# Attention of a graph network: visit joints loaded in another encoding, some small VectorE operations merged or moved

## What was changed

Four things, all in `attend`, with the tables that `visit_tables` writes once for them.

- The joints come from DRAM as 0 or minus BIG (`joint`), and a second table (`taken`, one row of 4 values per visit) holds them as 1 or 0. The conversion in each turn goes; one small load per turn is added (7 in place of 6), and one store in `visit_tables`.
- `run` and `top` are halves of one tile `maxima`, so that their two ends lie side by side, and `ends` is made by one product.
- The carries are scanned straight into `around`, which has a half for each parity of turn. The copies through `last` and out of `carry` go; the one into column 0 stays.
- minus BIG is added to the exponent of the shrink factor before ScalarE's Exp, so the Exp gives 0 where the node isn't shared. VectorE's step after the Exp goes, TensorE and SyncE wait on other semaphores (`shrink_up`, `keep_in`), and a copy of `taken` into `shrink` is put ahead of `diff`.

```diff
@@ -432,6 +432,8 @@
         same0 = sb("same0", [P, NC])
         whole = sb("whole", [P, NC])
         alike = sb("alike", [P, NC])
+        taken = sb("taken", [P, NC, H])
+        joint = sb("joint", [P, NC])
         local_t = sb("local_t", [P, V])
         src_t = sb("src_t", [P, V], I32)
         bcast = ps("bcast", [P, 2, CH])
@@ -473,8 +475,9 @@
                 sp.dma_start(M.apart.rearrange("(c p h) e -> h p c e", p=P, h=H)[h], same[:, :, :]).then_inc(stored, 16)
             sp.dma_start(by_visit(M.alike), alike[:, :].unsqueeze(2), allow_slow_non_contiguous=True).then_inc(stored, 16)
             sp.dma_start(by_visit(M.whole), whole[:, :].unsqueeze(2), allow_slow_non_contiguous=True).then_inc(stored, 16)
-            sp.dma_start(by_visit(M.goes_on), same0[:, :].unsqueeze(2), allow_slow_non_contiguous=True).then_inc(stored, 16)
-            sp.wait_ge(stored, 32 + (8 + H) * 16)
+            sp.dma_start(by_visit(M.joint), joint[:, :].unsqueeze(2), allow_slow_non_contiguous=True).then_inc(stored, 16)
+            sp.dma_start(M.taken.rearrange("(c p) h -> p c h", p=P), taken[:, :, :]).then_inc(stored, 16)
+            sp.wait_ge(stored, 32 + (9 + H) * 16)
 
         @block.tensor
         def _(pe):
@@ -561,6 +564,8 @@
             dve.wait_ge(prevs, 16)
             link.run(dve.tensor_tensor(same[:, :, :], dst_f[:, :, :], prev_f[:, :, :], ALU.is_equal))
             link.run(dve.tensor_copy(same0[:, :], same[:, :, 0]))
+            dve.tensor_scalar(taken[:, :, :], same0[:, :].unsqueeze(2).broadcast_to([P, NC, H]), 1.0, None, ALU.mult)
+            dve.tensor_scalar(joint[:, :], same0[:, :], -1.0, BIG, ALU.add, ALU.mult)
             link.run(dve.tensor_scalar(same[:, :, :], same[:, :, :], -1.0, BIG, ALU.add, ALU.mult))
             dve.tensor_reduce(alike[:, :], same[:, :, 1:P], AX.X, ALU.min)
             dve.tensor_reduce(whole[:, :], same[:, :, :], AX.X, ALU.min).then_inc(cols, 1)
@@ -1009,7 +1014,7 @@
 
 
     NI = S.NI
-    TABLES = 6
+    TABLES = 7
     with ExitStack() as ctx:
         sb, ps, sem = allocators(nc, ctx, f"attend{layer}", M.context)
         G = sb("G", [P, 2, U, ROW])
@@ -1021,18 +1026,17 @@
         apart = sb("apart", [R, 2, P + 1])
         whole = sb("whole", [H, 2, U])
         alike = sb("alike", [H, 2, U])
-        goes_on = sb("goes_on", [H, 2, U + 1])
+        joint = sb("joint", [H, 2, U + 1])
+        taken = sb("taken", [1, 2, H])
         lists = sb("lists", [2, S.V], I32)
         tile_r, block_r = lists[0:1, :], lists[1:2, :]
         er = sb("er", [P, R])
-        run = sb("run", [R, P])
-        top = sb("top", [R, P])
+        maxima = sb("maxima", [R, 2 * P])
+        run, top = maxima[:, 0:P], maxima[:, P:2 * P]
         ends = sb("ends", [R, 2, U])
-        last = sb("last", [H, 1])
-        carry = sb("carry", [H, U + 1])
         back = sb("back", [H, U + 1])
-        around = sb("around", [H, 2, U])
-        through = sb("through", [H, 2, U])
+        around = sb("around", [H, 2, 2, U + 1])
+        through = sb("through", [H, U])
         spread = sb("spread", [R, 2, U])
         start = sb("start", [R, 2])
         low = sb("low", [P, R])
@@ -1055,9 +1059,9 @@
         index_up, tables_up = ([sem(f"{n}{p}") for p in range(2)] for n in ("index_up", "tables_up"))
         gathered = [sem.lasting(f"gathered{p}") for p in range(2)]
         (tiles_up, hotT_up, hot_up, el_turned, er_up, ends_up, ends_in, around_up, start_in, top_up, top_turned,
-         diff_up, weights_up, shrink_up, shrunk_up, keep_in, keep_up, weighed, summed, added, linked) = (sem(n) for n in (
+         diff_up, weights_up, shrink_up, keep_in, keep_up, weighed, summed, added, linked) = (sem(n) for n in (
              "tiles_up", "hotT_up", "hot_up", "el_turned", "er_up", "ends_up", "ends_in", "around_up", "start_in",
-             "top_up", "top_turned", "diff_up", "weights_up", "shrink_up", "shrunk_up", "keep_in", "keep_up", "weighed",
+             "top_up", "top_turned", "diff_up", "weights_up", "shrink_up", "keep_in", "keep_up", "weighed",
              "summed", "added", "dve_linked"))
         ready, weighed_dve = sem("ready"), sem("weighed_dve")
         passed_pe, passed_pool = sem("passed_pe"), sem("passed_pool")
@@ -1107,9 +1111,10 @@
                 sp.dma_start(local_b[:, p, :], row.broadcast_to([P, U * P])).then_inc(tables_up[p], 16)
                 sp.dma_start(local_c[:, p, :], M.local_col[:, bass.ds(v, U)]).then_inc(tables_up[p], 16)
                 sp.dma_start(apart[:, p, 0:P], M.apart[bass.ds(v * H, R), :]).then_inc(tables_up[p], 16)
-                for out, table, w in ((whole, M.whole, U), (alike, M.alike, U), (goes_on, M.goes_on, U + 1)):
+                for out, table, w in ((whole, M.whole, U), (alike, M.alike, U), (joint, M.joint, U + 1)):
                     line = table[bass.ds(v, w)].rearrange("(o n) -> o n", o=1)
                     sp.dma_start(out[:, p, :], line.broadcast_to([H, w])).then_inc(tables_up[p], 16)
+                sp.dma_start(taken[:, p, :], M.taken[bass.ds(v, 1), :]).then_inc(tables_up[p], 16)
 
             def attributes(i, p):
                 sp.load(blocks, block_r[:, bass.ds(i * U + EARLY[layer - 1] * QUAD, QUAD)])
@@ -1158,7 +1163,7 @@
 
                 sp.wait_ge(gathered[p], j * (16 * U) + 16 * U)
                 sources(i + 2, p)
-                sp.wait_ge(shrunk_up, i + 1)
+                sp.wait_ge(keep_in, i + 1)
                 sp.wait_ge(hot_up, 4 * i + 4)
                 tables(i + 2, p)
                 sp.wait_ge(gate_turned, i + 1)
@@ -1234,13 +1239,13 @@
                 pe.matmul(ends_p, K.head_of[:, :], ends[:, :, :], start=True, stop=True).then_inc(ends_in, 1)
                 yield
                 hold(pe, around_up, i + 1, passed_pe)
-                pe.matmul(start_p, K.rows_of[:, :], around[:, :, :], start=True, stop=True).then_inc(start_in, 1)
+                pe.matmul(start_p, K.rows_of[:, :], around[:, p, :, 0:U], start=True, stop=True).then_inc(start_in, 1)
                 yield
                 hold(pe, top_up, i + 1, passed_pe)
                 pe.transpose(top_p, top[:, :], K.ident[0:R, 0:R])
                 pe.transpose(old_p, start[:, 0:1], K.ident[0:R, 0:R]).then_inc(top_turned, 1)
                 yield
-                hold(pe, shrunk_up, i + 1, passed_pe)
+                hold(pe, shrink_up, i + 1, passed_pe)
                 pe.matmul(keep_p, K.ones[:, :], shrink[:, :], start=True, stop=True).then_inc(keep_in, 1)
                 yield
 
@@ -1355,7 +1360,7 @@
         @block.vector
         def _(dve):
             regs = [dve.alloc_register(f"dve{layer}_tile{u}") for u in range(U)]
-            LINKS = 16
+            LINKS = 14
 
             def one_hot(p, j):
 
@@ -1372,26 +1377,22 @@
                 dve.wait_ge(tables_up[p], j * (16 * TABLES) + 16 * TABLES)
                 dve.tensor_scalar(hotT[:, :, :].rearrange("p u e -> p (u e)"), local_b[:, p, :], K.row[:, 0:1], None, ALU.is_equal)\
                     .then_inc(hotT_up, 1)
-
-
-                link.run(dve.tensor_scalar(through[:, 0, :], goes_on[:, p, 1:U + 1], -1.0, BIG, ALU.add, ALU.mult))
-                dve.tensor_tensor(through[:, 1, :], through[:, 0, :], alike[:, p, :], ALU.add)
+                dve.tensor_tensor(through[:, :], joint[:, p, 1:U + 1], alike[:, p, :], ALU.add)
                 yield
 
                 dve.wait_ge(el_turned, i + 1)
                 link.run(dve.tensor_tensor_scan(run[:, :], apart[:, p, 0:P], elT, -BIG, ALU.add, ALU.max))
                 link.run(dve.tensor_tensor_scan(top[:, ::-1], apart[:, p, P:0:-1], run[:, ::-1], -BIG, ALU.add, ALU.max))
-                dve.tensor_scalar(ends[:, 0, :], K.visit_of[:, :], run[:, P - 1:P], None, ALU.mult)
-                dve.tensor_scalar(ends[:, 1, :], K.visit_of[:, :], top[:, 0:1], None, ALU.mult).then_inc(ends_up, 1)
+                dve.tensor_tensor(ends[:, :, :], K.visit_of[:, :].unsqueeze(1).broadcast_to([R, 2, U]),
+                                  maxima[:, P - 1:P + 1].unsqueeze(2).broadcast_to([R, 2, U]), ALU.mult).then_inc(ends_up, 1)
                 yield
 
                 dve.wait_ge(ends_in, i + 1)
-                link.run(dve.tensor_copy(last[:, :], carry[:, U:U + 1]))
-                dve.tensor_copy(carry[:, 0:1], last[:, :])
-                dve.tensor_tensor_scan(carry[:, 1:U + 1], whole[:, p, :], ends_p[:, 0:U], last[:, 0:1], ALU.add, ALU.max)
-                link.run(dve.tensor_tensor_scan(back[:, U - 1::-1], through[:, 1, ::-1], ends_p[:, 2 * U - 1:U - 1:-1], -BIG, ALU.add, ALU.max))
-                dve.tensor_copy(around[:, 0, :], carry[:, 0:U])
-                dve.tensor_tensor(around[:, 1, :], through[:, 0, :], back[:, 1:U + 1], ALU.add).then_inc(around_up, 1)
+                last = around[:, 1 - p, 0, U:U + 1]
+                dve.tensor_copy(around[:, p, 0, 0:1], last)
+                dve.tensor_tensor_scan(around[:, p, 0, 1:U + 1], whole[:, p, :], ends_p[:, 0:U], last, ALU.add, ALU.max)
```

(15 more changed lines are left out.)

## The computation

```python
el = jnp.sum(feat * al, axis=-1)
er = jnp.sum(feat * ar, axis=-1)
e = jax.nn.leaky_relu(el[src] + er[dst], NEG_SLOPE)
emax = jax.ops.segment_max(e, dst, num_segments=N)
ex = jnp.exp(e - emax[dst])
denom = jax.ops.segment_sum(ex, dst, num_segments=N)
a = ex / denom[dst]
msg = feat[src] * a[:, :, None]
rst = jax.ops.segment_sum(msg, dst, num_segments=N)
```

## Baseline

| | |
|---|---|
| time, median of 3 runs | 8126.38 us (8107.14 to 8137.39) |
| profiled execution | time 8112.04 us, span 8110.3 us |
| busy over the span | PE 81%, DVE 72%, POOL 66%, ACT 56% |
| mean granted TensorE clock | 0.89 |

### One profiled run, no edit

One profiled execution on the slowest core, in us unless ns is written; L12 is line 12 of the kernel. 1 busy time (PEld: TensorE's weight loads), 2 busy tenths in 40 slices (PEclk: granted clock), 3 DMA queues, 4 the chain that ended last, 5 costly groups with the idle time before them and its releaser, 6 DMA issues. The chain is left out here.

```text
span 8110.3 us, 163341 instructions
## 1 busy us (share of the span) xinstructions
PE 6536.1 (81%) x31398; PEld 4618.5 (57%) x31401; DVE 5813.2 (72%) x16890; ACT 4537.1 (56%) x14218; POOL 5348.2 (66%) x5301
## 2 busy tenths in 40 slices
PE   0579989889889759998898889408888888888879
PEld 0446656556556535656565556206666666666668
DVE  4577777777777767787787777777666666666633
ACT  0467777878777557787878787542222222222222
POOL 1177777777777377777777777427777777777711
PEclk9878888888888878888888888659999999999989
DMA  2556666666665545555555555555555555555533
GB/s 56 167 155 183 179 182 179 182 181 180 182 181 157 162 132 157 155 158 156 158 154 159 155 157 157 173 184 158 163 155 156 163 154 157 162 155 157 164 110 110
DMA packets 814564, 1286.17 MB, mean 159 GB/s; under 512 B 458756, under 2 KB 548664, under 8 KB 812922
## 3 DMA queue, kind: packets, MB, share of 16 engines
q0 software_dynamic: 266736, 753.44, 32.2%
q1 hardware_dynamic: 547690, 532.08, 21.7%
q10 hardware_dynamic: 80, 0.02, 0.0%
HBM read 1088.41 MB, written 249.36 MB: 165 GB/s over the span
## 5 line engine op out<-in xcount | busy, mean ns | idle before, releaser
L1204 POOL DMA_INDIRECT attend_G<-table,attend_index x3392 | 3459.4, 1020 | 1164.8 <-issue 821.5
L1345 ACT ACTIVATE attend_G<-attend_G 128x64 f32<-128x64 f32 x9984 | 2446.7, 337 | 6.8
L1253 PE MATMUL attend_psP<-attend_G,attend_hot 128*128 128x260 f32 x6656 | 2261.4, 457 | 133.0 <-DVE all_acc L1459 65.1
L1752 POOL DMA_INDIRECT messages_G<-h,messages_index x1696 | 1734.3, 1023 | 567.7 <-issue 434.3
L1253 PEld LDWEIGHTS attend_psP<-attend_G,attend_hot 128*128 128x128 f32 x6656 | 1252.0, 211 | 589.8 <-DVE all_acc L1459 235.5
L1459 DVE TENSOR_TENSOR all_acc<-all_acc,attend_psP 128x260 f32 x3120 | 1305.6, 418 | 158.2 <-PE attend_psP L1253 47.3
L1806 PE MATMUL messages_psP<-messages_G,messages_hot 128*128 128x256 f32 x3328 | 883.9, 395 | 85.0 <-DVE all_acc L1905 83.7
L1843 ACT ACTIVATE messages_gate<-messages_psG 128x512 f32<-128x512 f32 x416 | 248.4, 597 | 1086.2 <-PE messages_psG L1798 1086.2
L1798 PE MATMUL messages_psG<-messages_W,messages_hidden 128*128 128x256 f32 x3328 | 851.6, 386 | 0.0
L1905 DVE TENSOR_TENSOR all_acc<-all_acc,messages_psP 128x256 f32 x1664 | 694.6, 417 | 205.7 <-DVE messages_G L1887 85.8
L1281 PE MATMUL attend_psH<-attend_V,attend_hidden 128*128 128x256 f32 x3328 | 833.7, 380 | 0.0
(11 more groups left out here) (256 smaller groups left out, 8297.7 us busy)
## 6 DMA issues: line engine op xcount, KB each, us to landing
gates<-attend_gate SPq DMA_DIRECT2D x214, 512.0 KB, 3.2
attend_local_b<-local_row SPq DMA_DIRECT2D x212, 512.0 KB
messages_early<-gates SPq DMA_DIRECT2D x212, 512.0 KB
attend_G<-table,attend_index POOLq DMA_INDIRECT x3392
attr<-in_edge_attr_dram SPq DMA_DIRECT2D x96, 512.0 KB, 6.4
attend_rbf<-attr SPq DMA_DIRECT2D x848, 32.0 KB
messages_G<-h,messages_index POOLq DMA_INDIRECT x1696
messages_rbf<-attr SPq DMA_DIRECT2D x848, 32.0 KB
```

What stands on the lines that cost most here:

```text
L1204: pool.indirect_dma_start(G[:, p, u, :], None, M.table, bass.IndirectOffsetOnAxis(index[:, p, u:u + 1], 0))\
L1253: pe.matmul(psP[:, u % BANKS, 0:ROW], hot[:, p, u, :], G[:, p, u, :], start=True, stop=True).then_inc(summed, 1)
L1345: ins = act.activation(row, row, ACT.Copy, scale=G[:, p, u, h * HW + D:h * HW + HW])
L1752: pool.indirect_dma_start(G[:, p, u, :], None, M.h3, bass.IndirectOffsetOnAxis(index[:, p, u:u + 1], 0))\
```

## A guess before measuring

The prediction took a ring of GpSimd gathers and TensorE work to bound each of 208 attention turns. It summed 8126 - 18 + 3 = 8111, rounded down to 8108 us, 8 times in 10 between 8060 and 8142.

## Timing with the edit

Run time went up by 5.7%.

The changed kernel takes 8592.63 us (8546.86 to 8614.95, 3 runs) where the kernel before took 8126.38: ratio 1.057, 95% interval 1.049 to 1.064. It is slower by 466 us. The profiled executions differ by 8590.9 - 8110.3 = 480.6 us.

The account below looks back on a forecast made before the run.

Parts of the forecast that it names:

- the deleted scaling: VectorE's scaling after the Exp, each turn: removal saves 0.21 us, late in the turn, ahead of 1.5 us of slack.
- the 1.5 us in front of each turn's first add: VectorE idle at the first add of nearly every turn, taken as slack waiting for TensorE: 108.4 / 72 us.
- The 8158 us named for the slower side: Copy ahead of the exponents' difference delays ScalarE's weights 0.14 us a turn: 29 us more, none gained; slower had chance 0.10.
- 0.74 forecast: VectorE work removed per turn, in us: product of the ends 0.22, carry copy 0.14, scaling 0.21, joints' conversion 0.17.
- the removed product and copy: Product of the ends (0.22 us) and copy of the carry (0.14), placed late in the turn, ahead of the slack.
- The 3 us counted for the new table's store: One small store of the additional table, made once, estimated to add 3 us.
- the half of the joints' conversion that was counted as a gain of 18 us: Conversion between first and second add, ahead of TensorE's sixth sum: 0.17 x 208 = 35 us, half counted, 18.
- a ring of gathers and sums: GpSimd's gathers and TensorE's sums wait for each other, closing each of 208 turns; gathers with idle 21.8 us a set.

## Review

### Why the prediction was wrong

It said 8108 us, between 8060 and 8142, and gave "slower" one chance in ten. The kernel took 8592.63.

**The main cause.** VectorE's preparation of the next turn is a list of steps, handed out one by one in fixed places after given adds of the 16 visits. The change deleted one of them, the scaling of the shrink factor after ScalarE's Exp. So the step behind it, the keep step, which reads the shrink factors after TensorE has copied them to all partitions (the keep product), moved from after the add of visit 14 to after that of visit 12. There it waits 2.5 us in every turn, as TensorE computes the keep product only after its sum of visit 15. VectorE works in order, so its last three adds, the last quarter of the next turn's one-hot matrix and the next turn's first add wait too; TensorE needs the whole matrix for its first sum of a turn and the first add for its fifth. With one empty step put in, which returns the keep step to visit 14 and leaves all else of the change, the kernel took 8130.86 us, 1.0006 of the kernel before, measured with it at 8123.91 (0.9996 to 1.0015). The kernel before, with only that step's place and that of the scaling ahead of it moved up, took 8437.92 us. The Trainium skill (PSUM — Partial Sum Buffer, "Engine vs sequencer instructions") calls VectorE's queue "strict FIFO"; by that rule a wait there holds back work that is ready. The trace agrees: the one-hot quarter, which needs nothing of the keep product, started 1.0 us after the product was read, at 4516.35.

**The failed step.** The prediction treated the deleted scaling as 0.21 us of VectorE time, late in a turn and ahead of 1.5 us of slack. That is right for the instruction's own time and wrong for the step around it. The step was also a place in the order of eight, and its deletion moved the next one by two adds, ahead of an answer that could not be there yet. The trace of before had the numbers, in the add of visit 12 and TensorE's keep product:

```profile
4513.66 0.42 DVE L1459 TENSOR_TENSOR all_acc<-all_acc,attend_psP 128x260 f32 x1 [0.21 <-DVE all_acc L1459]
...
4514.92 0.38 PE L1244 MATMUL attend_psE<-attend_shrink,all_ones 1*128 1x8 f32 x2
```

The add ended at 4514.08 and the product began 0.84 us later, so a keep step right behind this add must wait.

A second reading of the prediction was wrong too: the 1.5 us in front of each turn's first add were taken as slack, in which VectorE waits for TensorE. In all 208 turns VectorE spends 1.10 us there on loading the tile numbers into its registers, which is not counted as busy (1093 to 1153 ns each), and the add comes 0.4 to 0.5 us after the load ended, before and after the change. So there was next to no slack to absorb a stop of VectorE. No run moved this load; that it sets the first add is read from these times.

The 8158 us named for the slower side came from another cause, a copy ahead of the exponents' difference; the kernel with the keep step put back contains that copy and shows no loss.

**How a 2.5 us stop became 2.4 us a turn.** The profile lists VectorE as idle for 1.5 us ahead of each first add, and one could expect that to absorb part of the stop. It did not, as most of it is the register load, and it comes after the last add: 106.5 us in 75 turns remain in the changed kernel, 1.4 each. Part of the loss is direct, part goes with TensorE's granted clock. Single turns show it (turn, length, busy us of PE, PEld, DVE, ACT, POOL, clock). Two turns before:

```profile
3617.31:3637.74 20.43, 18.27 (x87) 12.08 (x86) 17.03 (x59) 16.67 (x58) 15.54 (x17) 0.92 0.56 162
3703.43:3726.26 22.83, 21.18 (x87) 13.63 (x86) 17.12 (x59) 17.17 (x59) 16.83 (x18) 0.78 0.56 161
```

and two after:

```profile
3658.99:3683.24 24.25, 22.04 (x88) 13.96 (x87) 16.57 (x55) 17.63 (x61) 16.38 (x17) 0.79 0.51 147
3683.24:3706.78 23.54, 21.68 (x87) 13.92 (x87) 16.35 (x55) 16.75 (x57) 16.72 (x16) 0.78 0.48 133
```

At about the same clock, 0.78 to 0.79, a turn was 22.8 us before and 23.5 to 24.3 after: about 1.1 us is the waits. From 3600 to 5100 us the kernel before had 49 of 69 turns at 0.92, of 20.4 to 21.3 us, and 15 at 0.78; its mean turn was 21.4 to 21.5. The changed kernel had all 62 at 0.78 or 0.79, with a mean of 23.9. By these rows the other 2.4 - 1.1 = 1.3 us or so is an estimate of what the lower clock costs. A cut through the turn gives nearly the same: from TensorE's keep product to the next first add the mean grew from 3.30 to 4.54 us, which is the direct part, and the rest of the turn from 18.17 to 19.36 us, where the clock fell from 0.86 to 0.74. The clock was not varied by itself, so this division is read, not shown; the common cause of both is shown, as both go when the keep step is put back (clock 0.79 to 0.86).

**The rest of the prediction.** The removed work was real and worth nothing. With the keep step put back, VectorE was busy 1142.33 us of 1500 instead of 1190.71, some 0.7 us less a turn, against 0.74 forecast. (The forecast counted four instructions fewer in a turn and it is five, 53.9 for 58.9, as two further copies went and one came.) Its waits for TensorE took most of the saving up, but not at the first add, where the wait stayed at 1.5 us. They grew at two reads of TensorE's products in the middle of the preparation, at the second of them from 38.5 to 54.1 us. These are the rows of the first, before and with the keep step put back, from 3600 to 5400 us, 73 turns each:

```profile
DVE attend_last L1389 <- PE attend_psA L1234: 71.4, 73, 1.9
...
DVE attend_around L1392 <- PE attend_psA L1239: 97.1, 73, 1.9
```

So the removed product and copy were not late in a turn, as the prediction had them: in the turn around 4510 us they stand between the adds of visits 4 and 6 (at 4503.70 and 4505.08), in its first half. The 3 us counted for the new table's store are not seen either; the first add of the run came at 445.0 us in the changed kernel and at 446.5 before. Even the half of the joints' conversion that was counted as a gain of 18 us did not show: in the same 1800 us TensorE's wait for the gathered rows grew from 65.7 to 84.4 us. That was the mechanism named, a ring of gathers and sums, and by this row it took all of the saving and not half. In the changed kernel this ring no longer closes the turn: that wait is 13.4 us, and TensorE waits 68.0 us for VectorE's first adds instead.

**How the loss travels.** With only the last one-hot quarter made ahead of the keep step, 8593 became 8273 us, so most of the loss goes once the matrix that TensorE needs whole at the start of a turn no longer stands behind the wait (the wait itself fell from 2.5 to 1.2 us there too). Only 0.4 us a turn of this came back between the keep product and the next first add (4.54 to 4.15 us); the larger part came back in the rest of the turn, with the clock there going from 0.74 to 0.81. With TensorE computing the keep product two sums earlier, 8593 became 8213 us; VectorE's wait was gone, and TensorE had a new one for ScalarE's Exp, 1.2 us in most turns.

### What to carry to other kernels

Where steps are handed out by position to fixed slots between other work, deleting one moves all behind it. Before costing a removed instruction, list what every later step waits for and when, in the trace of before, that answer comes; then put an empty step in the old place, or move the producer along. Here a saving on an engine that waits for others was worth nothing, while a wait brought forward on the same engine cost 2.4 us a turn, as ready work stood behind it. And before idle time is called slack, look for instructions that do not count as busy: here a register load filled most of it, and the profile named another engine.

### What the runs showed of the hardware

VectorE's load of 16 tile numbers into registers took 1.10 us in each of 208 turns, in both kernels.

The granted clock of TensorE fell in every turn of the changed kernel at the same place, soon after its head. The head of one turn and the stretch behind it:

```profile
3658.99:3665.49 6.50, 4.58 (x27) 2.91 (x26) 6.33 (x18) 6.48 (x28) 5.02 (x5) 0.97 0.71 214
3665.49:3675.70 10.21, 10.21 (x30) 5.74 (x31) 7.35 (x28) 4.26 (x8) 6.21 (x7) 0.52 0.40 111
```

In the head TensorE was busy for 4.58 of 6.50 us, in between waits for adds, at nearly full clock. In the 10.2 us after it, it had no gap at all and ran at the 1.2 GHz level. In a fast turn of the kernel before the head was denser and the low stretch short; a slow one looks much like those of the changed kernel:

```profile
3617.31:3624.81 7.50, 5.86 (x33) 3.42 (x31) 6.80 (x20) 7.50 (x32) 5.67 (x7) 0.98 0.69 201
3624.81:3628.20 3.39, 3.39 (x13) 1.92 (x12) 3.01 (x13) 1.51 (x3) 2.57 (x3) 0.55 0.57 160
...
3703.44:3709.81 6.37, 4.74 (x28) 2.89 (x26) 6.12 (x19) 6.37 (x28) 4.85 (x6) 1.00 0.68 196
3709.81:3720.05 10.24, 10.22 (x30) 5.75 (x31) 7.57 (x30) 5.36 (x12) 7.28 (x8) 0.50 0.44 124
```

From 3600 to 5100 us all 63 low stretches of the changed kernel lasted 10.2 us. Of the 70 of the kernel before, 50 lasted 3.4 us, 5 lasted 6.8 and 15 lasted 10.2. With the early keep step every turn has the long low stretch that only some turns had before.

So here idle time at the head of a turn is followed by work at half the speed, and a busy share of 90% can hide it. The Trainium skill (TensorE: Matmul & The Clock Gate, "Part 1: The HAM clock gate") says that the clock is set by how busy the engine has been of late, with half speed as the idle state. These rows agree that the low level follows a part of the turn with gaps, 4.58 of 6.50 us busy here. Why the low stretch then lasts 10.2 us in one turn and 3.4 us in another was not tested by itself.
